# The last two sequences' work moved into the last two head groups, first loads and the passage reordered, attention loops written out

## The diff under test

It has four parts. (1) The load of the first sequence comes first of all, its norm and transposes run inside the preparation block while the weights load, and the weights are loaded in two lots. (2) At the passage to the attention the constant rows of `q_stack` are cleared by GpSimd, those of `k_stack` are set to one in a single VectorE pass (two bf16 ones written as one float32 word), TensorE starts its row-maximum products without waiting for the constants, and the stack loads of groups 2 and 3 are issued after the values and the first rows. (3) The hardware loops of the attention become Python loops, so all 16 bodies are written out on all engines, GpSimd's too. (4) The last tile pair and the ffn of sequence 14, and the first two tile pairs of sequence 15, move into groups 2 and 3 of the last body, in banks that the row maxima no longer use; the tail keeps two tile pairs and the ffn of sequence 15, and its output is stored in halves.

```diff
+LAST_TILES_AT = ((2, 28), (2, 31), (2, 34))
+LAST_SMALL3_AT = ((2, 36), (2, 37), (3, 0), (3, 1), (3, 2), (3, 3))
+LAST_APPLY3_AT = tuple((3, 4 + t) for t in range(NT))
+LAST_QUANT3_AT = (((3, 8), (3, 9), (3, 10), (3, 11)), ((3, 12), (3, 13), (3, 14), (3, 15)))
+LAST_TURN3_AT = ((3, 13), (3, 14), (3, 20), (3, 21))
+LAST_FFN3_AT = ((3, 17), (3, 18), (3, 24), (3, 25))
+LAST_OWN_AT = (((3, 19), (3, 22), (3, 26)), ((3, 27), (3, 30), (3, 34)))
...
+            first_loads = [
+                (xn[:, 0:KC, :], w_ffn.rearrange("(o p) n -> p o n", p=P)),
+                (b_qk[:], b_attn[0:2 * D].rearrange("(c p) -> p c", p=P)),
+                (w_attn_sb[:], w_attn.rearrange("(k p) n -> p k n", p=P)),
+                (b_v[:], b_attn[2 * D:3 * D].rearrange("(c p) -> p c", p=P)),
+                (w_proj_sb[:], w_proj.rearrange("(k p) n -> p k n", p=P)),
+                (b_rows[:, 0, :], b_ffn.partition_broadcast(B3)),
+                (b_rows[:, 1, :], b_proj.partition_broadcast(B3)),
+            ]
             loads = [
...
                 @block.sync
                 def _(sp):
+                    sp.dma_start(x_ahead[:], x_view[0]).then_inc(sem["x_ahead_loaded"], 16)
+                    for dst, src in first_loads:
+                        sp.dma_start(dst, src, allow_slow_non_contiguous=True).then_inc(first_loaded, 16)
                     sp.wait_ge(prep, 1)
                     for dst, src in loads:
                         sp.dma_start(dst, src, allow_slow_non_contiguous=True).then_inc(weights_loaded, 16)
-                    for name in STEPS:
-                        sp.sem_inc(sem[name], CREDIT)
                     sp.wait_ge(weights_loaded, 16 * len(loads))
...
+                @block.scalar
+                def _(act):
+                    for name in STEPS:
+                        act.sem_inc(sem[name], CREDIT)
+
+                    act.wait_ge(sem["small1"], at("small1", 0, SMALL))
+                    for t in range(NT):
+                        nc.scalar.activation(x_ahead[:, t, :], x_ahead[:, t, :], ACT.Identity,
+                                             bias=small1[:, 0, NT + t:NT + t + 1],
+                                             scale=small1[:, 1, NT + t:NT + t + 1]).then_inc(sem["applied0"], 1)
+                    for u in range(NU):
+                        act.wait_ge(sem["turned0"], at("turned0", 0, u + 1))
+                        nc.scalar.activation(xt0[:, :, 2 * u * P:2 * (u + 1) * P],
+                                             ps[:, Z_BANK[u % 2], :].rearrange("p (k t) -> p k t", k=KC),
+                                             ACT.Identity).then_inc(sem["feature_major0"], 1)
...
+                    nc.vector.memset(stats1[:], 1.0).then_inc(stats_made, 1)
+                    dve.wait_ge(stats_made, 1)
+                    dve.wait_ge(sem["x_ahead_loaded"], at("x_ahead_loaded", 0, 16))
+                    for t in range(NT):
+                        nc.vector.bn_stats(stats1[:, NT + t, :], x_ahead[:, t, :]).then_inc(sem["stats0"], 1)
+                    dve.wait_ge(sem["stats0"], at("stats0", 0, NT))
+                    small_chain(dve, 0, "small1", stats1, small1)
+
+                    dve.wait_ge(first_loaded, 16 * len(first_loads))
...
+                    for u in range(NU):
+                        pe.wait_ge(sem["applied0"], at("applied0", 0, 2 * u + 2))
+                        if u >= 2:
+                            pe.wait_ge(sem["feature_major0"], at("feature_major0", 0, u - 1))
+                        for k in range(KC):
+                            for a in range(2):
+                                last = nc.tensor.transpose(ps[:, Z_BANK[u % 2], (2 * k + a) * P:(2 * k + a + 1) * P],
+                                                           x_ahead[:, 2 * u + a, k * P:(k + 1) * P], ident[:])
+                        last.then_inc(sem["turned0"], 1)
                     pe.wait_ge(prep, PREP_TURN)
...
+                    def store_last(s, par):
+                        for half in range(NHALF):
+                            tiles = slice(half * TPH, (half + 1) * TPH)
+                            sp.wait_ge(sem["residual3"], at("residual3", s, (half + 1) * NU // 2))
+                            sp.dma_start(out_view[s][:, tiles, :], x_b[:, par, tiles]).then_inc(last_stored, 16)
...
-                    for g in range(NG):
+                    for g in range(2):
                         load_stack(0, g)
                     load_v(0, 0)
+                    sp.wait_ge(q_cleared, 1)
                     rows(0, 0)
+                    for g in range(2, NG):
+                        load_stack(0, g)
                     body(0, 0, tiles=False, ffn=False)
                     body(1, 1, ffn=False)
-                    with sp.Fori(1, n_seq // 2 - 1) as r:
+                    for r in range(1, n_seq // 2 - 1):
                         body(2 * r, 0)
                         body(2 * r + 1, 1)
                     body(n_seq - 2, 0)
                     body(n_seq - 1, 1, last=True)
                     load_mid(n_seq - 1, 1)
                     store_out(n_seq - 2, 0)
-                    store_out(n_seq - 1, 1)
-                    sp.wait_ge(sem["out_stored"], at("out_stored", n_seq, 0))
+                    store_last(n_seq - 1, 1)
+                    sp.wait_ge(sem["out_stored"], at("out_stored", n_seq - 1, 0))
+                    sp.wait_ge(last_stored, 32)
...
-                        if t == 0:
-                            pe.wait_ge(sem["heads_read"], at("heads_read", s, NG * NHALF))
+                        if t % TPH == 0:
+                            pe.wait_ge(sem["heads_read"], at("heads_read", s, (NG - 1) * NHALF + t // TPH + 1))
...
+                    def last_pieces(s, par, at_unit):
+
+                        if at_unit == LAST_TILES_AT[0]:
+                            heads_turn(s - 1, 1 - par, NT - 2, M_BANK[0])
+                            heads_turn(s - 1, 1 - par, NT - 1, M_BANK[1])
+                        if at_unit == LAST_TILES_AT[1]:
+                            y_turn(s - 1, NU - 1, M_BANK[2])
+                        if at_unit == LAST_TILES_AT[2]:
+                            proj(s - 1, NU - 1, M_BANK[0])
+                        for u in range(NU):
+                            if at_unit == LAST_TURN3_AT[u]:
+                                if u >= 2:
+                                    pe.wait_ge(sem["residual3"], at("residual3", s - 1, u - 1))
+                                turn3(s - 1, u, M_BANK[1 + u % 2])
+                            if at_unit == LAST_FFN3_AT[u]:
+                                ffn3(s - 1, u, M_BANK[1 + u % 2])
+                        for b in range(2):
+                            if at_unit == LAST_OWN_AT[b][0]:
+                                if b == 0:
+                                    pe.wait_ge(sem["residual3"], at("residual3", s - 2, NU))
+                                heads_turn(s, par, 2 * b, O_BANK)
+                                if b == 0:
+                                    pe.wait_ge(sem["residual2"], at("residual2", s - 1, NU))
+                                else:
+                                    pe.wait_ge(sem["residual2"], at("residual2", s, b))
+                                heads_turn(s, par, 2 * b + 1, M_BANK[0])
+                            if at_unit == LAST_OWN_AT[b][1]:
+                                y_turn(s, b)
+                            if at_unit == LAST_OWN_AT[b][2]:
+                                proj(s, b, M_BANK[0])
...
-                    pe.wait_ge(prep_b, N_PREP_B)
+                            if last:
+                                last_pieces(s, par, (g, n))
+
                     for k in FIRST_ITEMS:
                         max_item(0, k)
                     max_turn(0, 0)
+                    pe.wait_ge(prep_b, N_PREP_B)
                     body(0, 0, tiles=False, ffn=False)
                     body(1, 1, ffn=False)
-                    with pe.Fori(1, n_seq // 2 - 1) as r:
+                    for r in range(1, n_seq // 2 - 1):
                         body(2 * r, 0)
                         body(2 * r + 1, 1)
                     body(n_seq - 2, 0)
@@ -1297,36 +1380,24 @@
...
-                    for t in range(2):
-                        heads_turn(n_seq - 1, 1, t, M_BANK[t])
-                    for b in range(NU):
-                        y_turn(n_seq - 1, b, E_BANK[2])
-                        if b + 1 < NU:
-                            for a in range(2):
-                                heads_turn(n_seq - 1, 1, 2 * b + 2 + a, M_BANK[a])
-                        pe.wait_ge(sem["residual2"], at("residual2", n_seq - 1, b))
-                        proj(n_seq - 1, b)
-                        if b in (1, 2):
-                            for u in (2 * b - 2, 2 * b - 1):
-                                if u >= 2:
-                                    pe.wait_ge(sem["feature_major3"], at("feature_major3", n_seq - 2, u - 1))
```

(129 more changed lines are left out.)

10 lines of the change are left out of this document (removed).

## The program it belongs to

```python
x = x + mamba(LN(x))     # in 256->1024, causal conv of 4, state scan over 1024 steps, out 512->256
x = x + ffn(LN(x))       # both operands quantised to FP6 in blocks of 32, one 256x256 product, bias
x = x + attn(LN(x))      # 16 heads of 16, causal softmax over 1024, output projection
x = x + ffn(LN(x))       # the same quantised product again
```

## Baseline

| | before |
|---|---|
| median of 3 runs | 3851.21 us (3849.5 to 3852.32) |
| the profiled execution | 3853.31 us, span 3851.6 us |
| TensorE matmul busy | 3557.9 us (92%) |
| VectorE busy | 3230.1 us (84%) |
| ScalarE busy | 2381.1 us (62%) |
| mean granted TensorE clock | 0.973 |
| TensorE share of the chain that ended last | 45% |

### Its profile

One profiled execution on the slowest core, in us unless ns is written; L12 is line 12 of the kernel. 1 busy time (PEld: TensorE's weight loads), 2 busy tenths in 40 slices (PEclk: granted clock), 3 DMA queues, 4 the chain that ended last, 5 costly groups with the idle time before them and its releaser, 6 DMA issues.

```text
span 3851.6 us, 72093 instructions
## 1 busy us (share of the span) xinstructions
PE 3557.9 (92%) x21704; PEld 1941.3 (50%) x21960; DVE 3230.1 (84%) x5945; ACT 2381.1 (62%) x4226; POOL 340.7 (9%) x523
## 2 busy tenths in 40 slices
PE   5899999999999997599999999999999999999997
PEld 2555555555555554244455455444544544545544
DVE  4899999999999987788888887887887887888884
ACT  4566666666666663176666666665665666666663
POOL 0000000000000000011111111111111111111110
PEclk9999999999999998699999999999999999999998
DMA  2122222222222212544433343343244333444311
GB/s 79 36 80 77 84 90 85 85 77 80 77 77 98 78 67 92 86 75 77 73 68 62 74 84 55 64 84 70 54 80 73 62 75 67 74 74 80 55 24 44
DMA packets 160076, 278.86 MB, mean 72 GB/s; under 512 B 26912, under 2 KB 77280, under 8 KB 151584
## 3 DMA queue, kind: packets, MB, share of 16 engines
q1 hardware_dynamic: 159776, 275.02, 31.1%
HBM read 172.18 MB, written 101.71 MB: 71 GB/s over the span
## 4 chain that ended last, share of the span: by engine, by line
PE 45%; DVE 9%; issue 4%; ACT 1%; DVEq 0%; POOL 0%; ACTq 0%; DMA 0%; another core or an unknown queue 0%; POOLq 0%; SPq 0%
PE ps L1175 12%; PE ps L1136 11%; PE ps L1158 10%; DVE m_part L1429 5%; PE ps L1219 3%; PE ps L1201 3%; PE ps L1140 2%; PE ps L1184 1%; ACT prob L1340 1%; PE ps L199 1%; DVE xn_c L267 1%; DVE xq_c L262 1%; PE ps L1192 0%; PE ps L1210 0%; DVE k_stack L1520 0%
## 5 line engine op out<-in xcount | busy, mean ns | idle before, releaser
L1340 ACT ACTIVATE prob<-ps 128x512 f32<-128x512 f32 (+1 forms) x2432 | 1269.6, 579 | 745.6 <-PE ps L1158 535.2
L1429 DVE TENSOR_REDUCE m_part<-ps 128x1 f32<-128x512 f32 (+3 forms) x2432 | 1448.8, 655 | 286.1 <-PE ps L1136 140.0
L1136 PE MATMUL ps<-k_stack,q_stack 96*128 96x512 bf16 (+3 forms) x3072 | 858.5, 334 | 91.0 <-DVE ps L1523 42.5
L1158 PE MATMUL ps<-q_stack,k_stack 128*128 128x512 bf16 (+3 forms) x2816 | 734.1, 323 | 7.6 <-ACT prob L1340 2.2
L1413 POOL TENSOR_SCALAR_AFFINE_SELECT prob<-prob 128x512 f32<-128x512 f32 x512 | 333.8, 664 | 3442.8 <-ACT prob L1340 3442.8
L1175 PE MATMUL ps<-prob,v_sb 128*17 128x512 f32 (+3 forms) x6144 | 584.2, 499 | 42.8 <-issue 27.6
L1136 PEld LDWEIGHTS ps<-k_stack,q_stack 96*128 96x128 bf16 x3072 | 290.2, 98 | 406.0 <-DVE m_part L1429 228.6
L484 PE MATMUL ps<-xt,w_in_sb 128*128 128x512 f32 x1024 | 464.2, 600 | 5.2 <-ACT xc_pad L705 3.7
L1158 PEld LDWEIGHTS ps<-q_stack,k_stack 128*128 128x128 bf16 x3072 | 270.0, 98 | 276.8 <-ACT prob L1340 85.9
L1140 PE MATMUL ps<-mask_qk,ident_h 128*128 128x128 bf16 x2048 | 397.1, 222 | 0.0
L1175 PEld LDWEIGHTS ps<-prob,v_sb 128*17 128x17 f32 x6144 | 142.3, 97 | 326.4 <-issue 241.3
(11 more groups left out here) (139 smaller groups left out, 4204.8 us busy)
## 6 DMA issues: line engine op xcount, KB each, us to landing
parts_dram<-part SPq DMA_DIRECT2D x192, 256.0 KB, 2.1
q_stack<-parts_dram SPq DMA_DIRECT2D x384, 128.0 KB, 4.3
k_stack<-parts_dram SPq DMA_DIRECT2D x384, 128.0 KB, 6.4
v_dram<-v_aug SPq DMA_DIRECT2D x16, 1088.0 KB, 4.2
v_sb<-v_dram SPq DMA_DIRECT2D x16, 1088.0 KB, 5.8
x_ahead<-in_L_attn_a_x SPq DMA_DIRECT2D x16, 1024.0 KB, 5.2
x_res<-in_L_attn_a_x SPq DMA_DIRECT2D x16, 1024.0 KB, 7.5
mid_dram<-x_mid SPq DMA_DIRECT2D x16, 1024.0 KB, 5.0
```

The source lines that it names most:

```text
L1136: last = nc.tensor.matmul(out_cols, q_stack[0:STACK, h, qt * P:(qt + 1) * P], k_stack[0:STACK, h, seg * BANK:seg * BANK + w], start=True, ...
L1158: last = nc.tensor.matmul(ps[:, E_BANK[x % 3], m * w:(m + 1) * w], k_stack[:, h, kb * P:(kb + 1) * P], q_stack[:, h, q0:q0 + w], start=Tru ...
L1340: nc.scalar.activation(prob[:, y % PROBS, j * PACK[i]:(j + 1) * PACK[i], 0:w], ps[:, E_BANK[x % 3], 0:PACK[i] * w].rearrange("p (h q) -> p ...
L1429: nc.vector.tensor_reduce(m_part[:, seg, j:j + heads, qt], src, axis=AX.X, op=ALU.max, negate=True).then_inc(sem["max_read"], 1)
```

## Timing with the edit

Change in run time: -2.4%.

The changed kernel takes 3756.05 us (median of 4 runs, 3755.26 to 3758.52) against 3850.36 us for the kernel before on the same chip (3847.52 to 3852.32). The ratio is 0.9757, with a 95% interval of 0.974 to 0.9774: 2.4% faster, 94 us.

The account below looks back on a forecast made before the run. The prediction took TensorE to set the pace in the attention, through standstills and lower clock. Savings of 46 (loop), 22 (passage), 13 (start) and 13 (end) sum to 94 us, giving 3757 us, range 3728 to 3790.

Parts of the forecast that it names:

- the loop of the attention: Attention loop on TensorE: writing out six turns, each with a gap and slow products behind it, was to save 46 us.
- range for an iteration: Attention loop: each of six iterations, written out, was to lose 6 to 9 us, 36 to 54 in all.
- The passage: Passage to the attention: first row maxima wait for three VectorE fills; one 7 us fill left beside loads, about 22 us saved.
- The start: Kernel start: the first input transposes, after 18.69 us without TensorE work, move beside the preparation, about 13 us saved.
- The end: Kernel tail: 24 us come off, but moved products lengthen groups 2 and 3 by about 11, net 13 us saved.
- 7 of 18 us of products: Groups 2 and 3 at the end: some 18 us of moved products were to lengthen them by only about 11.
- The risk that was named: Twelve newly written-out bodies: engines starving 10 us in each would mean a loss of 26 us, 3877 us; slower 0.03.

## Afterwards

### Why the prediction was right, and where its terms missed

The predicted time, 3757 us, was met to 1 us, and that closeness is luck in part: two terms of the sum missed in opposite directions, by 6 us and by 5 us. The main cause was named rightly: the loop of the attention, written out, brings nearly half of the gain. All loops put back cost 43.6 us, the old end put back 8.9 us, and the old place of the first sequence together with the old fills 31.4 us, 83.9 us in all. With the 9.7 us that the rest of the new start brings at the end of the front, this is 93.6 of the 94.3 us between the medians.

**The main cause, the loop of the attention.** The prediction put six turns at 6 to 9 us, 46 us in all; the traces show 47.9 us between the starts of the norm chains of the third and the last body, and with all loops put back the kernel took 3799.7 us in place of 3756.1. The size held; the make-up did not. Six iterations jump back only five times, and the entry into the loop cost nothing: the third body's norm chain was 41.1 us ahead, the first reductions 40.8 us. The five turns cost 7.1 to 8.8 us each, 38.8 us over the 135.4 us of a written-out body; the other 9 us lay in the other looped bodies. The prediction's range for an iteration had room for such a part, but named no cause for it.

**Why a turn costs: the code is fetched late.** With TensorE's loop alone put back, 27.7 us came back and five turns of 5.2 to 5.9 us each stood in the trace: TensorE idle for 3.7 to 4.1 us with no other engine to wait for, then sixteen products in 3.19 us at the half clock (1.2 GHz) that take 1.70 us at the full one. That the price goes with the jumps is shown by iterations of four bodies, which turn twice: 7.7 us at each turn, 3781.6 us in all. What TensorE waits for is shown by the packets: each of the five gaps holds one 16 KB instruction transfer, and TensorE goes on 1.8 to 2.1 us after it has ended. VectorE, looped alone, stands in the same way at its five turns, and goes on 1.7 to 2.0 us after an instruction transfer of its own. Written out, the program is longer and yet makes fewer instruction transfers, 145 and 88 in place of 169 and 131. The Trainium skill says in "Runtime: NRT & Kernel Launch", section "Instruction fetch mechanics", that fetching ahead is sequential, and that a taken branch to code outside the window has to fetch it before it can go on. The traces agree with that, by the transfer in each gap of 3.7 to 4.1 us and by the free entry into the loop, which jumps nowhere. The Trainium skill gives in "Advanced Engine Details and Errata", section "Control Flow Timing", about 108 ns for a compare-and-branch; as an estimate that would be 0.5 us for five turns, and here the measured 5 to 9 us for each turn decide.

**The smaller part of the loop's price is VectorE's.** The prediction argued from TensorE alone. VectorE's loop alone cost 22.8 us: 7 us because one small operation of the norm chain took 0.6 us in place of 0.17 in each body, 7 us at its own five jumps back, and 9 us that VectorE then waited for TensorE. TensorE had waited for VectorE's late reductions, and its products behind that ran in part at the lower clock: matmuls were busy for 3575.0 us in place of 3560.0. The two loops alone sum to 50.5 us, more than the 43.6 us of all loops; part of the two prices must overlap, but where they do was not shown. Why one small operation takes longer in looped code is not known either. The looped code has 2460 register operations more on VectorE, and no run separates these from other causes.

**The passage, predicted 22 us, gave 22.1 us.** The three fills on VectorE set the first reductions of the row maxima; with them put back, those came 20.9 us later even with TensorE free to start (its first row-maximum products ran at 1547.45, the reductions at 1569.22), since the reductions follow the fills on the same engine. In the changed kernel the load of the first keys ends last, at 1538.08, 4.5 us after the remaining fill.

**The start, predicted 13 us, gave 18.7 us, and 13 us was right for neither part.** The term was taken from one gap of TensorE, for moving the first sequence beside the preparation. The first product of the front moved from 50.30 to 28.08; 15.0 us of this came from the move, and 7.2 us from the rest of the new start, above all, it seems, from loading the weights in two lots, which had not been counted. At the end of the front the move was worth 9.0 us and the rest 9.7 us. The lead shrinks on the way: 22.2 us at the first product, 20.9 us at the scans of the fourth sequence (366.46 to 345.60), 18.7 us at the front's last operation. Some of this may be scatter, as five other kernels with the same start made their first reductions anywhere from 1538.46 to 1541.81 us, against 1539.28.

**The end, predicted 13 us, gave 8.2 us.** With the old end the kernel took 3765.0 us. The tail behind the last read of the heads became 27.4 us shorter (66.2 to 38.8 us); the prediction had 24, though its own terms, 66.2 less 31 and 10, give 25. But the last body up to that read became 19.2 us longer (124.5 to 143.7 us from its norm chain), where 11 were predicted. The mis-sized step is the belief that 7 of 18 us of products would fit into idle time: none did. Against the kernel with the old end, TensorE is busy for 17.2 us more in that stretch (118.99 to 136.23 us), and its idle time rises from 5.6 to 7.5 us. One place where it stands is seen from 3678 to 3684: the chain runs through ScalarE's norm and six VectorE operations of the quantisation, and TensorE is busy for 3.15 of these 6 us. Behind it the clock falls, to a mean of 0.83 from 3680 to 3690.

**The risk that was named, late fetching of written-out code, did not occur:** the written-out bodies all took 135.4 us. Late fetching is what the loop suffered from at its jumps.

### What to carry to other kernels

Count the turns of a loop, not its iterations, and compare an iteration's steps with written-out code of the same body: if the step at the turn is longer, writing the loop out (or making its body longer) gives that back, here 7 to 9 us a turn, of which TensorE's own stream is 5 to 6. Look at each engine's loop by itself: here the second engine's loop cost nearly as much (22.8 us) as the first one's (27.7 us). Do not count on idle time for work that is moved from a tail into a body until the trace shows who fills it: here 17.2 us of moved products made the body 19.2 us longer.

### What was unexpected on the hardware

A fill of 32 partitions of bf16 took 13.7 us on GpSimd (32x16384), and 6.88 us on VectorE when as many bytes were written as 32x8192 32-bit words; VectorE's fill of 2 partitions by 16384 bf16 took 13.71 us. So on VectorE a fill was priced here by its elements in a partition, not by its partitions, and elements of twice the width halve it.

An engine that jumped back stood until 1.7 to 2.1 us after its instruction transfer had ended, on TensorE and on VectorE alike, at all ten turns of the two kernels that loop one engine alone.

Looped code slowed VectorE inside the bodies too (0.6 to 2 us of 135.4 in each where it alone was looped), while TensorE's looped bodies, at 135.3 us, were as fast as written-out ones.
